# A pre-norm graph layer: first-pass sums and deviations shared out anew, cosines compared in PSUM, counts masked from three row buffers

### Which function is being tuned?

```python
# x (64, 128, 1024), adj used as weight (128, 128), bias (128,), gumbel (1024*1024, 2)
h = relu(layernorm(x, axis=-1))
xp = transpose(h, (2, 0, 1))                          # 1024 nodes, 64, 128
x_avg = xp.mean(axis=1)
x_norm = x_avg / max(norm(x_avg, axis=-1), 1e-12)
sim = ((x_norm @ x_norm.T + 1) * 0.5).reshape(-1)
adj = (sim + gumbel[:, 0] > 1 - sim + gumbel[:, 1]).reshape(n, n)
adj_sym = clip(adj + adj.T, 0, 1)
nmask = clip(adj_sym + eye(n), 0, 1)
common = nmask @ nmask.T
valid = adj_sym * (common > 1) > 0
struct = where(valid, common / common.max() * common, 0)
W = adj * struct
deg = W.sum(axis=0)
dinv = where(deg > 0, deg ** -0.5, 0)
Wn = dinv[:, None] * W * dinv[None, :]
xw = einsum('nbt,to->nbo', xp, weight)
out = x + transpose(einsum('sd,sbt->dbt', Wn, xw) + bias, (1, 2, 0))
```

### Which lines change?

- First pass: of every eight additions TensorE does five instead of four, GpSimd three instead of four.
- The reciprocal deviation comes from one power (exponent -0.5) on GpSimd, in place of a root on ScalarE, a reciprocal on VectorE and four refining operations on GpSimd. ScalarE, and no longer VectorE, copies the group's numbers away.
- Similarity: VectorE subtracts the two gumbel columns ahead of the cosines (eight buffers, all loaded early) and compares the cosine in PSUM with the difference. The two score chains on ScalarE, VectorE and GpSimd are gone. Splits of the kept tiles move from ahead of the sums to within and behind the comparisons.
- Counts: three PSUM row buffers in place of two; the upper part of a row is started ahead of the previous row's lower part. VectorE multiplies the counts by the mask straight from PSUM into float16; ScalarE squares them later, off to the side; GpSimd's splits are gone. The column sums are the diagonal of Gram products of the masked counts, taken out by a product with the identity and a reduction.

```diff
-                nc.gpsimd.tensor_tensor(t, y, y, ALU.mult).then_inc(pool_step, 1)
-                ... (t*v, 3-t, y*t)
+                nc.gpsimd.tensor_tensor(r, ve4[:, q, :], minus_half[:, :], ALU.pow).then_inc(pool_step, 1)
                 nc.gpsimd.tensor_tensor(m, mv[:, q, :, 0], r, ALU.mult)
                 nc.gpsimd.tensor_tensor(m, zeros[:, :], m, ALU.subtract).then_inc(signal, 1)
...
+        POOL_ADDS = ((0, 0), (1, 0), (1, 1), (2, 0), (3, 0), (3, 1))
+        PE_ADDS = tuple((u, k) for u in range(4) for k in range(4) if (u, k) not in POOL_ADDS)
...
             def pass1(it, first):                      # GpSimd
                 for u in range(4):
-                    newton(u % 2, ...)
-                    if not (first and u == 0):
-                        add(*((it, u - 1) if u else (it - 1, 3)), 1)
+                    spread(u % 2, it * 4 + (u + 1), rstd_made, it * 8 + (base1 + 2 * u))
+                    if u == 2:
+                        add(it, 1, 1)
+                    elif u == 0 and not first:
+                        add(it - 1, 3, 1)
                     add(it, u, 0)
...
                         normalise(x1[4 * u + k], h1[(4 * u + k) % 8], u % 2, k, h_made)   # ScalarE
+                    nc.scalar.activation(kept_rn(g), rn[:, u % 2, :, :], ACT.Copy)
...
-            for p, (i, c0, c1) in enumerate(SIM_PIECES):      # ScalarE: sim_h, one_m; GpSimd: score1; VectorE: score0
-                nc.scalar.activation(sim_h[i % 2][:, c0:c1], big[i % 2][:, c0:c1], ACT.Copy, scale=0.5, bias=0.5)
-                nc.scalar.activation(one_m[i % 2][:, c0:c1], sim_h[i % 2][:, c0:c1], ACT.Copy, scale=-1.0, bias=1.0)
-                nc.gpsimd.tensor_tensor(score1[i % 2][:, c0:c1], one_m[i % 2][:, c0:c1],
-                                        gum[i % G_RING][:, 2 * c0 + 1:2 * c1:2], ALU.add)
+            def make_less(i):                                  # VectorE; 0 to 3 ahead of the sums' end, 4 behind it
+                dve.wait_ge(g_loaded[i], 16)
+                nc.vector.tensor_tensor(less[i], gum[i][:, 1:2 * N:2], gum[i][:, 0:2 * N:2], ALU.subtract)
...
-                nc.vector.tensor_tensor(adj_m[:, i, c0:c1], score0[i % 2][:, c0:c1], score1[i % 2][:, c0:c1],
+                nc.vector.tensor_tensor(adj_m[:, i, c0:c1], big[i % 2][:, c0:c1], less[i][:, c0:c1],
                                         ALU.is_gt).then_inc(adj_made, 1)
+                if 1 <= p <= 3:
+                    make_less(p + 4)
+                if 5 <= p <= 6:
+                    low_plain(0, p - 5)
...
+                nc.vector.tensor_tensor(m16[:, i, :], row_ps[i % 3], adj_m[:, i, :], ALU.mult).then_inc(m_kept, 1)
+                nc.vector.scalar_tensor_tensor(out=m_self, in0=m_self, scalar=1.0, in1=m_self,
+                                               op0=ALU.is_gt, op1=ALU.mult).then_inc(m_made, 1)
...
+            def degree(i):                                     # TensorE
+                pe.wait_ge(m_made, i + 1)
+                for j in range(NB):
+                    m = m16[:, i, j * P:(j + 1) * P]
+                    mm = nc.tensor.matmul(gram_ps[:, j * P:(j + 1) * P], m, m, start=(i == 0 and j * P % HALF == 0),
+                                          stop=(i == NB - 1), skip_group_check=True)
...
+            for i in range(NB):
+                upper(i)
+                if i >= 2:
+                    lower(i - 1)
+                if i >= 4:
+                    degree(i - 4)
+            lower(NB - 1)
+            for i in range(NB - 4, NB):
+                mm = degree(i)
```

More of the change, by code:

```diff
@@ L101, in bass_preln_graph_layer @@
         goutf = gout[:, :, :].rearrange("p a n -> p (a n)")
[L102 to L107, removed]
+        region_f = region_a[:, :, :].rearrange("p a n -> p (a n)")
+        gum = ([goutf[:, 0:2 * N], goutf[:, 2 * N:4 * N], nm_f[:, 2 * N:4 * N], xring_f[:, 0:2 * N],
+                xring_f[:, 2 * N:4 * N]] + [region_f[:, 2 * N * s:2 * N * (s + 1)] for s in range(3)])
+        less = [g[:, 0:N] for g in gum]
         x_sum = xring[:, 4, :]
@@ L153, in bass_preln_graph_layer @@
         rnorm = sb("rnorm", [P, NB])
+        deg = sb("deg", [P, NB])
         dinv = sb("dinv", [P, NB])
@@ L163, in bass_preln_graph_layer @@
         norm_ps = big[1][:, 0:NB]
-        deg_ps = xwp[0][:, 0:NB]
+        gram_ps = xwp[0]
+        row_ps = big + [xwp[1]]
         r_ps = xwp[1]
@@ L180, in bass_preln_graph_layer @@
         x_loaded = [sem(f"x_loaded{s}") for s in range(16)]
-        g_loaded = [sem(f"g_loaded{s}") for s in range(G_RING)]
+        g_loaded = [sem(f"g_loaded{s}") for s in range(NB)]
         dve_step = sem("dve_step")
@@ L202, in bass_preln_graph_layer @@
         sim_done = sem("sim_done")
[L203 to L206, removed]
+        less_made = sem("less_made")
         adj_made = sem("adj_made")
@@ L210, in bass_preln_graph_layer @@
         nm_odd = sem("nm_odd")
+        upper_done = sem("upper_done")
         common_done = sem("common_done")
         c16_made = sem("c16_made")
-        sq_common = sem("sq_common")
-        more_than_one = sem("more_than_one")
+        m_kept = sem("m_kept")
+        m_made = sem("m_made")
         a_made = sem("a_made")
         deg_done = sem("deg_done")
+        ondiag_made = sem("ondiag_made")
+        deg_made = sem("deg_made")
         degs_made = sem("degs_made")
         dinv_made = sem("dinv_made")
-        ahi_made = sem("ahi_made")
-        alo_pool = sem("alo_pool")
-        alo_dve = sem("alo_dve")
         diagd_made = sem("diagd_made")
@@ L327, in _ @@
                 load_gumbel(i)
[L328 to L332, removed]
+            for i in range(5, NB):
+                for s in range(8 + 2 * (i - 5), 10 + 2 * (i - 5)):
+                    sp.wait_ge(h_made, 4 * GROUPS - 15 + s)
                 load_gumbel(i)
@@ L338, in _ @@
                 load_x(s, s)
-            sp.wait_ge(common_done, len(PIECES))
+            sp.wait_ge(rrow_done, 1)
             load_x(4, 4)
@@ L458, in pass1 @@
                         if not (first and u < 2):
[L459 to L462, removed]
-                            else:
-                                act.wait_ge(h_used, g * 2 + (k - 5))
+                            before = ((u + 2) % 4, k)
+                            whole = it if u >= 2 else it - 1
+                            if before in POOL_ADDS:
+                                act.wait_ge(pool_added, whole * 6 + (POOL_ADDS.index(before) + 2))
+                            else:
+                                act.wait_ge(h_used, whole * 10 + (PE_ADDS.index(before) + 1))
+                            if k == 3 and u % 2:
                                 act.wait_ge(xw_done, it * 2 + u // 2)
-                        if k == 2 and not (last and u == 3):
-                            act.wait_ge(ve_made, g + 2)
-                            root((u + 1) % 2, sd_made)
                         normalise(x1[4 * u + k], h1[(4 * u + k) % 8], u % 2, k, h_made)
+                    nc.scalar.activation(kept_rn(g), rn[:, u % 2, :, :].rearrange("p a k -> p (a k)"),
+                                         ACT.Copy).then_inc(rn_saved, 1)
                     if u % 2 == 0 and not (first and u == 0):
                         keep_xw(it * 2 + (u // 2 - 1), (u + 3) % 4)
+            act.wait_ge(consts, 2)
+            nc.scalar.activation(col_s[:, 0:1], ones[:, 0:1], ACT.Sqrt)
             pass1(0, True, False)
@@ L484, in _, with high_op, sums @@
             keep_xw(CACHED - 1, 3)
-            act.wait_ge(xw_kept, 4)
[L486 to L501, removed]
+            def high_op(out, src):
+                nc.scalar.activation(out, src, ACT.Copy).then_inc(a_hi_made, 1)
+            def sums(n, par):
+                for i, s in ((OP_S1, s_1), (OP_S2, s_2), (OP_S4, s_4), (OP_S3, s_3)):
+                    act.wait_ge(s_made, 4 * n + (i - 7))
+                    high_op(op_rest(par, i, 0), s)
+            act.wait_ge(xw_kept, 4)
+            for p in range(2):
+                if p:
+                    act.wait_ge(a_lo_made, 6)
+                for e in range(2):
+                    nc.scalar.activation(op_plain(p, e, 0), kept_xw(2 * p + e), ACT.Copy).then_inc(a_hi_made, 5 if e else 1)
             for i in range(0, NB, 2):
@@ L506, in _ @@
                 nc.scalar.activation(nm_m[:, i, :], sym_ps[i], ACT.Sign).then_inc(nm_even, 1)
[L508 to L521, removed]
+            for i in range(NB + 1):
+                if i < NB - 1:
+                    act.wait_ge(upper_done, i + 1)
+                    nc.scalar.activation(c16[:, i, (i + 1) * P:N], row_ps[i % 3][:, (i + 1) * P:N],
+                                         ACT.Copy).then_inc(c16_made, 1)
                 if i >= 1:
-                    high_a(i - 1)
-            high_a(len(PIECES) - 1)
-            act.wait_ge(deg_done, 1)
-            nc.scalar.activation(col_s[:, :], deg_ps, ACT.Sqrt).then_inc(degs_made, 1)
+                    act.wait_ge(m_made, i)
```

(159 more changed lines are left out.)

80 lines of the change are left out of this document (17 added, 63 removed).

### What does the profiler show before the change?

The page is one execution under the profiler, slowest core; times in us unless marked ns, Lnnn a source line. Parts: engine busy times, 40 slices in busy tenths (PEclk is TensorE's granted clock), DMA queues, the critical chain, the costliest instruction groups (busy, mean ns, idle before and its releaser), DMA issues.

```text
span 892.5 us, 13744 instructions
## 1 busy us (share of the span) xinstructions
PE 808.2 (91%) x4734; PEld 420.6 (47%) x4734; DVE 665.6 (75%) x995; ACT 473.4 (53%) x533; POOL 140.4 (16%) x157
## 2 busy tenths in 40 slices
PE   1878776583999999999999999999999999999998
PEld 0434342343444455555555555555555555555553
DVE  7999979888997667666666677677677676666763
ACT  3778846244443655555555555555555555555550
POOL 3889837434000000000000000000000000000000
PEclk9988989695899999999999999999999999999999
DMA  9999812201043232222222222323322222222112
GB/s 355 407 322 329 332 48 94 95 1 48 0 142 139 105 121 109 95 94 94 94 94 94 94 94 97 115 107 115 122 102 94 94 94 94 94 94 95 48 60 82
DMA packets 29115, 109.48 MB, mean 123 GB/s; under 512 B 3360, under 2 KB 3488, under 8 KB 28064
## 3 DMA queue, kind: packets, MB, share of 16 engines
q1 hardware_dynamic: 29088, 109.13, 32.6%
HBM read 75.56 MB, written 33.55 MB: 122 GB/s over the span
## 4 chain that ended last, share of the span: by engine, by line
PE 76%; DVE 9%; POOL 7%; issue 5%; ACT 2%; DMA 1%; POOLq 0%; SPq 0%; DVEq 0%; ACTq 0%
PE psum L1198 60%; PE psum L1189 8%; PE psum L1217 5%; POOL tt L408 5%; DVE tt L787 2%; DVE region_a L823 2%; PE psum L1156 1%; DVE stats L634 1%; DVE stats L635 1%; DVE region_a L820 1%; ACT tt L439 1%; DMA xring<-in_x_dram 1%; DVE region_a L778 1%; PE psum L1178 0%; PE psum L1084 0%
## 5 line engine op out<-in xcount | busy, mean ns | idle before, releaser
L1198 PE MATMUL psum<-tt,aop 128*128 128x512 f16 x1260 | 279.1, 379 | 0.5 <-DVE gout L930 0.5
L1198 PE MATMUL psum<-tt,region_a 128*128 128x512 f16 x1260 | 279.1, 379 | 0.4 <-DVE gout L930 0.4
L1198 PEld LDWEIGHTS psum<-tt,aop 128*128 128x128 f16 x1260 | 122.1, 98 | 142.8 <-issue 1.0
L1198 PEld LDWEIGHTS psum<-tt,region_a 128*128 128x128 f16 x1260 | 122.0, 98 | 142.7 <-issue 0.9
L939 DVE SCALAR_TENSOR_TENSOR gout<-psum,w_back,gout 128x512 f32<-128x512 f32 x90 | 67.4, 749 | 64.8 <-PE psum L1198 64.8
L930 DVE SCALAR_TENSOR_TENSOR gout<-psum,w_back,xring 128x512 f32<-128x512 f32 x120 | 89.4, 746 | 23.9 <-PE psum L1198 22.7
L602 ACT ACTIVATE s<-psum 128x512 f32<-128x512 f32 x28 | 16.7, 597 | 152.9 <-PE psum L1189 152.9
L947 DVE TENSOR_TENSOR region_a<-region_a 128x1024 f16<-128x1024 f32 x56 | 68.6, 1225 | 33.0 <-ACT region_a L593 33.0
L1043 PE MATMUL psum<-tt,ident 128*128 128x512 f32 x128 | 68.9, 690 | 25.8 <-ACT tt L439 25.8
L1189 PEld LDWEIGHTS psum<-w,region_a 128*128 128x128 f16 x1344 | 79.7, 98 | 13.4 <-issue 0.5
L1189 PE MATMUL psum<-w,region_a 128*128 128x128 f16 x1344 | 84.2, 219 | 0.0
(11 more groups left out here) (150 smaller groups left out, 807.0 us busy)
## 6 DMA issues: line engine op xcount, KB each, us to landing
xring<-in_x_dram SPq DMA_DIRECT2D x96, 512.0 KB, 4.7
out_dram<-gout SPq DMA_DIRECT2D x64, 512.0 KB, 2.6
region_a<-in_x_dram SPq DMA_DIRECT2D x32, 512.0 KB, 6.4
gout<-in_L_gnn_gumbel_dram SPq DMA_DIRECT2D x4, 1024.0 KB, 6.4
tt<-in_L_gnn_gumbel_dram SPq DMA_DIRECT2D x2, 1024.0 KB, 8.2
xring<-in_L_gnn_gumbel_dram SPq DMA_DIRECT2D x2, 1024.0 KB, 12.0
gout<-in_adj_dram SPq DMA_DIRECT2D x1, 64.0 KB, 4.9
bias_c<-in_L_gnn_bias_dram SPq DMA_DIRECT2D x1, 0.5 KB, 16.0
```

Source lines behind the costliest of these rows:

```text
L1198: mm = nc.tensor.matmul(bank, a[:, j * P:(j + 1) * P], tt[:, t, part, j, :], start=(opens and j == 0 and a is hi and part == 0), stop=(j = ...
```

### What were the times without the change?

| what | before |
|---|---|
| time, median of 3 | 895.45 us |
| the profiled execution | 894.29 us, span 892.5 us |
| first pass, up to the end of its sums | 0 to 120.6 us |
| norms of the rows | 120.6 to 131.4 us |
| similarity and comparison | 131.4 to 170.1 us |
| symmetric mask | 170.1 to 178.4 us |
| counts, masked squares, column sums | 178.4 to 215.0 us |
| scaling, up to the first product of the second pass | 215.0 to 224.8 us |
| second pass | 224.8 to 892.5 us |
| busy TensorE, VectorE, ScalarE, GpSimd | 91%, 75%, 53%, 16% |

### Did it help?

Change in run time: -5.0%.

The kernel after takes 850.15 us (median of 4 runs, 848.38 to 854.95) against 895.19 us before in the same comparison: ratio 0.9504, 95% interval 0.9463 to 0.9545, so about 45 us less. The profiled execution, the fastest of the four, took 848.38 us with a span of 846.6 us.

| stage | before | after | less | forecast |
|---|---|---|---|---|
| first pass, up to the end of its sums | 120.6 | 112.3 | 8.3 | first pass in all: 13 to 16 |
| norms of the rows | 10.8 | 7.5 | 3.3 | (not counted by itself) |
| similarity and comparison | 38.7 | 16.5 | 22.2 | 19 |
| symmetric mask | 8.3 | 8.0 | 0.3 | 1.5 more |
| counts, masked squares, column sums | 36.6 | 25.0 | 11.6 | 7 |

A forecast was written before the change was run, and what follows sets the result against it. Only three stages ahead of the unchanged long product stage were summed, bound by shared engine work, VectorE and TensorE: -15 (first pass) - 19 (similarity) + 1.5 (splits) - 7 (counts), about -40, giving 855 us; 843 to 869 in 8 of 10 cases.

The forecast's parts named there:

- The 1.24 us: Similarity stage: time of a VectorE comparison when alone, against 3.42 us while GpSimd adds; eight rows priced at it.
- Similarity, forecast 19 us less: Similarity stage: 38.7 us falls to some 20 us with GpSimd silent there, so 19 less.
- a margin for TensorE: Similarity stage: VectorE about 17 us, TensorE's products at 1.9 each nearly as much, so some 20 us.
- First pass, forecast 15 us less: First pass: saves about 13 to 16 us, entered as 15; less if TensorE's passes stay at 0.69.
- the price of a group: First pass: a group of four tiles falls from 6.54 to 5.6 us, bound by VectorE, ScalarE, TensorE and loads together.
- The 4.4 us: First pass, per group: GpSimd's 1.5 additions and three small operations after the change, about 4.4 us.
- the first four groups gain nothing: First pass: the first four groups are already bound by VectorE, so the pass saves about 13 to 16 us.
- Counts, forecast 7 us less: Counts stage: 36.6 us falls to 29 to 30; TensorE had waited for VectorE and ScalarE on two buffers.
- 26 us plus 3: Counts stage: TensorE's work after, about 26 us with the Gram products plus 3 for the diagonal.
- Mask, forecast 1.5 us more: After the similarity comparisons: VectorE's splits delay the row minima by 1.5 us.
- The rival: First pass: GpSimd's power over 4 us makes groups 8.5 us, the pass 30 us more, time 900 us; slower 0.03.

### Why was the prediction right, and where its steps missed?

The forecast was 855 us (843 to 869) and the kernel took 850.15, 45 us less than before where 40 were forecast. The main cause was the one named: VectorE's work in the similarity stage. That stage fell from 38.7 to 16.5 us, about half of the whole gain. Before, VectorE's comparison took 3.42 us beside GpSimd's score addition. The 1.24 us that the forecast took for such an operation alone belong to one that started 0.03 us ahead of GpSimd's addition; the size holds, as it took 1.23 with GpSimd silent. When that score addition alone was moved to VectorE in the old kernel, VectorE had ten operations more, each full-width one took 1.23 us, and the stage still fell to 32.8 us. The remaining 16.3 us came with the score chain gone: VectorE is busy for 16.27 us in the stage after, with eight rows of comparison, three subtractions and two splits, against 30.57 us with three operations per row in that run.

The Trainium skill, in "SBUF — State Buffer", section "SBUF: two separate sides", states that a VectorE operation with two SBUF inputs and a GpSimd operation that reads SBUF exclude each other for a whole instruction. The trace agrees: before, the comparison ended 1.09 us after GpSimd's addition, and with GpSimd made to add throughout the new stage, subtractions and splits took 1.62 to 2.68 us in place of 1.22, while comparisons with an input in PSUM stayed at 1.21.

- Similarity, forecast 19 us less, measured 22.2. The price was VectorE's operations plus a margin for TensorE; VectorE (16.3 busy) filled nearly the whole stage. TensorE (15.6 busy) kept up, at a granted clock of 1.00 where it had 0.87 before.
- First pass, forecast 15 us less, measured 8.3 up to the end of its sums. This step failed, in the price of a group first. A group was to take 5.6 us, with GpSimd's work at 4.4 no longer the limit; it took 6.07, and GpSimd's queue still set the pace. The 4.4 us counted the power as a small operation of less than 0.3 us; it takes 1.02, so that GpSimd's small operations take 1.6 us per group as before. They were also a sum of busy times, while the queue is a closed loop: in every second group it waits 1.5 us for a tile that its own result releases. With the power replaced by a product a group took 5.58 us, just the pace forecast. With VectorE's epsilon left out it took 5.91, so VectorE's waits were a consequence. With the additions split four to four as before it took 6.48 against 6.56 before: the new way to the deviation gave 0.08 us per group, the moved additions 0.41.
- The sum of the first pass did not follow from its price either. The forecast held that the first four groups gain nothing; 0.94 us for each of the other twelve are 11 us, and 15 need all sixteen. The first groups did gain: GpSimd began the third one 3.0 us earlier than before (22.85 against 25.85).
- The end of the pass also lost 1.8 us to the new subtractions on VectorE, beside which the power took 1.95 us in place of 1.02 and a small subtraction on GpSimd 1.06 in place of 0.20. The prediction did not price this collision.
- Norms, not counted by itself: 3.3 us less. The splits no longer stand in front of the sums, which had kept VectorE until 2.1 us after the last addition; the rest fits the higher granted clock in the profiled execution (1.00 against 0.84). This part is luck of that execution: with two row buffers in the counts, a stage that comes later, the same norms took 10.3 us at a granted clock of 0.67 and the sums ended at 113.95 in place of 112.33.
- Counts, forecast 7 us less, measured 11.6. The forecast took TensorE's waits on two buffers for what held the stage before, and TensorE's work for what would remain. The second holds: TensorE was busy for 21.2 us in 25.0. It had been put at 26 us plus 3 because the Gram products were added to the old work; they took 4.65 us and replaced column sums that had taken 4.72. The first holds in part. With two row buffers in place of three the stage took 32.3 us, TensorE waiting 6.9 us for VectorE's masking. But before, VectorE was busy for 33.0 of the 36.6 us, its product with the mask 3.04 us long where a split of GpSimd was under way and 1.22 where it started first. That left at most 3.6 us for waits that a buffer could remove; the 7.3 us are its worth after VectorE's work had fallen to 15.7 us. How much the smaller load would give with three buffers from the start no run shows.
- Mask, forecast 1.5 us more for the splits behind the comparisons: 0.3 us less. They ran while TensorE finished the first rows of the mask. The granted clock there was 0.56 before and 1.00 after, which may hide some of their cost.
- The rival, a power of over 4 us that makes the kernel slower, fell with the measured 1.02 us.

So the total came out close partly by luck. The first pass fell 6.7 us short of its forecast, and the counts, the norms, the similarity stage and the mask were 4.6, 3.3, 3.2 and 1.8 us better than theirs.

### What carries over to other kernels?

Price an engine that both feeds and waits for another by the loop in its queue, not by its busy sum: here 4.4 us of forecast work became 6.07 us per group, with a power that took 1.02 us where a small operation took 0.20 and a wait of 1.5 us in every second group. Before sharing elementwise work between VectorE and GpSimd, look at what each operation takes beside the other: here VectorE alone was faster with more operations. Reading one operand from PSUM took a comparison out of that contention, and a third buffer took 7 us of waits out of a two-engine exchange, once VectorE's load had been halved.

### What did the runs show that was not expected?

- A power on GpSimd takes 1.02 us for 128x4, five times a product of the same size (0.20 us).
- GpSimd's smallest operations are held up by VectorE as well: 1.06 us in place of 0.20 beside the subtractions.
- The last eight passes of TensorE's sums took 3.70 us in the profiled execution of the kernel after, at a granted clock of 1.00 (2.4 GHz), and 5.40 us in those of three of the experiments, at 0.69 (in part at the lower level, 1.2 GHz), ahead of unchanged work. TensorE had been idle just before them for 3.2 us in the first and 3.1 to 3.4 us in the others. In the runs with the old split of the additions and without the epsilon they took 5.98 and 6.71 us at 0.62 and 0.55. With the norms behind them such differences are worth 2 to 6 us and may account for part of the spread between executions. The granted clock is what differs; why it fell in one execution and not in another the traces do not show.
